# A four-layer attention kernel: where VectorE splits the context, and the order of block 0's masks, block 1's chain and the unit vectors

## The chip, the cores and the metric

The kernel runs on the 8 cores of one Trainium2 chip. Each core computes one of the 8 sequences by itself; nothing is exchanged. The metric is the device time in microseconds (us) of the slowest core; lower is better. Engines: TensorE (PE, with its weight loads PEld), VectorE (DVE), ScalarE (ACT), GpSimd (POOL) and SyncE (SP), which issues the DMAs.

## What is computed

The reference runs four layers on `x` (8, 256, 128), each with attention to the same context `ctx` (8, 512, 96). Cut to what matters here:

```
layer 0:  h += attention(ln(h), ln(h)); h += attention(ln(h), ctx)        # 16 heads of 64
          h += (lin * gelu(gate)) @ w_ff2
layer 1:  text = ln(x @ W_text); audio_p = ctx @ W_audio                  # one head of 128
          x = ln(softmax(text @ ln(audio_p).T / sqrt(128)) @ audio_p @ W_out + x)
layer 2:  x = ln(x) attended to itself; x += attention(ln(x), ctx)        # 16 heads of 8
          x += gelu(ln(x) @ w1.T) @ w2.T
layer 3:  q = rotate(rms(x) @ wq); k, v = ctx @ wkv; k = rotate(k)        # 16 heads of 8
          q = q / |q|; k = k / |k|
          x += softmax(q @ k.T * sqrt(8)) @ v @ wout
```

## The kernel before, in words

Everything is in float32. A sequence has 256 rows, held as two blocks of 128 (block 0 and block 1). Products that need it are computed as three products of a high and a low part (fp32r), so operands such as the context are split into `ctx_hi` and `ctx_lo`. PE writes PSUM banks; ACT and DVE copy out of them. A bank is used again only after its reader has signalled, and every use has its number in a table (FILL).

The program is a row of phases: self0 and cross0 (layer 0), self2 and cross2 (layer 2), l3a and l3b (layer 3, block 0 and block 1). Between and inside them run chains of small steps (`start`, `audio`, `mid0`, `mid1`, `keys2`, `keys3`, `mid2`, `mid3`, `end`), listed in STEPS. The table PARTS, written by hand, says where the steps of the chains stand: a row (chain, block, first step, step after the last, from, to) spreads those steps over the phase's own steps from..to. Each engine runs through the same table (`run_parts`) and emits its share of each step, so a move in PARTS moves a step on PE, ACT, DVE and POOL at once. Every engine works in program order.

- self0: per step, PE computes the scores of a pair of heads (L1217), DVE their negated maxima (L2112), ACT the exponentials (L1596), PE turns them (L648), ACT and DVE copy (L1338, L2130), PE multiplies with the values (L1253); ACT copies the scale (L1338), DVE scales (L2145). ACT copies each pair's next keys and queries (`pair_keys`), for which PE's next scores wait. Inside this phase stand the steps of `start` and `audio`. The context arrives turned in the bank `heads_out`; ACT copies it twice, to `ctx_hi` and to `ctx_t`, and DVE subtracts (L1700) and frees the bank, which the phase's first head outputs need.
- cross2 works in 32 units, in two blocks of four quads. For each unit PE computes scores (L1129) only to find maxima (DVE, L2112). After four, DVE puts the shift into the queries (L2121, L2122), PE turns them (L648), ACT copies four masks (L1338), and from then on PE computes shifted scores keys by queries (L1153, into the `turned` banks), ACT takes exponentials (L1616) and PE multiplies with the values (L1169). The first shifted product stands 7 steps behind the maxima; these 7 steps are the lead. The masks of a block are the turned queries, copied per head from a bank by ACT and DVE; the table QUERY_MASKS gives them to the steps qt, qm1, qm2, qm3 of a chain.
- Chain `mid2` of a block: t (PE turns self2's heads), heads_nat (DVE, L1823 and L1824), nat_t (PE, ACT copies), wo (PE L737, DVE adds L1735), m2_t (PE, ACT), stats, q (PE L818, DVE L2018), high (ACT copies the queries' high part), low (DVE, L1784), qt (PE turns), masks. Chain `keys3` turns layer 3's keys in four pieces, kt0 to kt3, each copied by ACT.
- Chain `mid3` of a block: t, nat_t, wo, stats, hat, m3_t, up, hidden (ACT, gelu), down, rms_t, squares, q, qrope (DVE), root (for block 0 ACT's square root between two table loads, L1579; for block 1 POOL's power), unit (DVE, L2079 and L1833), high (DVE, L2086), low (L1784), qt, masks.
- l3a and l3b have 8 units of two products each (L1198); ACT takes exponentials of 1024 columns (L1625), PE multiplies with the values (L1169).

PE also runs products into banks that nobody reads: `idle_products` (L662, counts in IDLE_PRODUCTS) and, in the lead, `products_ahead` (L667). In the profile one float32 product shows as two records.

Of the kernel before, what the change touches and what calls it, by code (L numbers as in the profile page):

```python
# [20 lines left out]
T, C = 512, 96  # L21
# [29 lines left out]
class Attention:  # L51
# [96 lines left out]
    "start": "stats hat ln1 ctx v1 v3 bo1",  # L148
# [82 lines left out]
def in_order(text):  # L231

    pieces = []
    for at, word in enumerate(text.split()):
# [10 lines left out]
    ("self0", [("start", 0, "ctx", "v1", 0, 1), ("start", 0, "v1", None, 2, 5), ("audio", 0, None, "ahat", 4, 5),  # L245
# [10 lines left out]
    ("", in_order("keys3.kt0 mid2.high mid2.low mid2.qt")),  # L256
    ("cross2", [("mid2", 0, "qm1", None, 0, 1), ("keys3", 0, "kt1", None, 0, 3), ("mid2", 1, None, "qm1", 3, 13),
                ("mid2", 1, "qm1", "qm2", 14, 15), ("mid2", 1, "qm2", None, 16, 17),
# [66 lines left out]
def bank_read(key):  # L325
    return f"{bank_name(key)}_bank_read"
# [11 lines left out]
def enter():  # L338
# [40 lines left out]
    ("mid3", 1, "nat_t"): 1, ("mid3", 0, "rms_t"): 1, ("mid3", 1, "m3_t"): 1, ("mid3", 0, "qt"): 5, ("mid3", 1, "down"): 2,  # L379
    ("self0", "start"): 0, ("cross0", "start"): 0, ("self2", "start"): 6, ("cross2", "start"): 2, ("l3a", "start"): 2, ("l3b", "start"): 4,  # L380
# [31 lines left out]
def program(nc, A, y_out):  # L412

    ctx = ExitStack()
    with ctx:
# [230 lines left out]
        def _(pe):  # L646
# [59 lines left out]
            def split_ready(name):  # L706

                pe.wait_ge(sem["late_split"], LATE_SPLITS.index(name) + 1)
# [134 lines left out]
            def chain(name, s):  # L843
# [22 lines left out]
                elif name == "audio":  # L866

                    yield "audio"
                    split_ready("waudio")  # L870
# [390 lines left out]
            def attention(ph):  # L1261
# [8 lines left out]
                if ph.shifted:  # L1270
# [3 lines left out]
                    for step in range(ph.steps):  # L1274
# [10 lines left out]
                        if step == ph.lead and ph.per_quad == 4:  # L1285
                            products_ahead(4)
# [47 lines left out]
        def _(act):  # L1334
# [103 lines left out]
            def chain(name, s):  # L1438
                if name == "start":
# [9 lines left out]
                    copy(ctx_hi[s][0:C, :], bank_of(key)[0:C, :]).then_inc(sem["ctx_high"], 1)  # L1449
                    copy(ctx_t[:, :], bank_of(key)[0:C, :]).then_inc(sem["ctx_high"], 1)  # L1450
# [238 lines left out]
        def _(dve):  # L1689
# [145 lines left out]
            def chain(name, s):  # L1835
                xs = x[0]
                if name == "start":
# [6 lines left out]
                    yield "ctx"  # L1844

                    dve.wait_ge(sem["ctx_high"], 2)
                    key = name, s, "ctx"
# [641 lines left out]
```

## Time and profile before

| | us |
|---|---|
| median of 3 runs | 277.45 |
| the runs | 276.85, 277.45, 294.51 |
| the profiled execution | 276.38 |
| its span, first to last instruction of the slowest core (core 4) | 274.5 |
| spans of the 8 cores | 271.4 to 274.5 |

The profile is one execution. Times in rows count from the start of the span of the core shown, core 4 unless another is named. A row of the timeline has the start, the duration, the engine, the line, the operation, what it writes and reads (bank and buffer numbers left out), the shapes, how many instructions are merged into it, and in brackets the idle time of the engine before it with what ended it.

### The profile page before, as it was taken

To read this page: it belongs to the slowest core of one execution; us is meant where nothing else is said; L and a number is where in the kernel's file an instruction comes from. 1 tells how busy PE (TensorE), PEld (TensorE's weight loads), DVE (VectorE), ACT (ScalarE), POOL (GpSimd) and SP (SyncE) were. 2 spreads that over 40 slices of the span, in tenths; PEclk is the share of its full clock that TensorE was granted. 3 is DMA by queue.
4 is the path that set the end of the run, shared out by engine and by line. 5 is a ranking of instruction groups with operands and counts; after the bars stand their busy time and mean duration, and the time that the engine had idled before them with its cause. 6 is when DMAs were issued, how large, how long until landed. Compare 5 with 4: busy or idle time off the path is not lost. (4 is left out here: it accounts for less than half of the span.)

```text
span 274.5 us, 5554 instructions; the slowest of 8 cores (271.4 to 274.5 us)
## 1 busy us (share of the span) xinstructions
PE 251.5 (92%) x1982; PEld 169.5 (62%) x1982; DVE 164.1 (60%) x431; ACT 169.8 (62%) x420; POOL 59.9 (22%) x91
## 2 busy tenths in 40 slices
PE   7988999999999999999999988998899998668994
PEld 6566566574555545558997876665765555555662
DVE  2056567744765556662655578974789883668622
ACT  2286855445666676764455245996679888467781
POOL 3488811021000000000101169981000001004000
PEclk9999999999999999999999999999999999999998
DMA  6999000000000000000000000000000000000000
GB/s 148 278 328 333 23 0 4 0 2 0 0 0 4 0 0 2 0 2 2 0 2 0 2 0 0 2 0 4 0 4 0 2 2 0 2 0 4 0 4 22
DMA packets 2637, 8.08 MB, mean 29 GB/s; under 512 B 273, under 2 KB 1138, under 8 KB 2354
## 3 DMA queue, kind: packets, MB, share of 16 engines
q1 hardware_dynamic: 2610, 7.72, 9.5%
q8 instruction: 17, 0.28, 0.4%
q14 instruction: 10, 0.08, 0.1%
HBM read 7.59 MB, written 0.13 MB: 28 GB/s over the span
## 5 line engine op out<-in xcount | busy, mean ns | idle before, releaser
L2112 DVE TENSOR_REDUCE nmax<-scores 128x1 f32<-128x512 f32 (+1 forms) x84 | 56.0, 686 | 19.0 <-PE scores L1217 9.8
L1596 ACT ACTIVATE probs<-scores,nmax 128x256 f32<-128x256 f32 (+1 forms) x48 | 27.5, 579 | 7.1 <-DVE nmax L2112 7.1
L2230 POOL TENSOR_TENSOR rstd<-var_eps,minus_half 128x2 f32<-128x2 f32 (+1 forms) x7 | 5.3, 764 | 118.8 <-DVE var_eps L1713 118.8
L648 PEld LDWEIGHTS turned<-first,probs 128*128 128x128 f32 x192 | 20.5, 140 | 14.7 <-issue 9.3
L1616 ACT ACTIVATE probs_t<-turned 128x512 f32<-128x512 f32 x48 | 26.6, 595 | 3.5 <-PE turned L1153 2.6
L1338 ACT ACTIVATE probs_t<-turned 128x512 f32<-128x512 f32 x24 | 14.3, 598 | 20.5 <-PE turned L648 20.3
L648 PE MATMUL turned<-first,probs 128*128 128x128 f32 x192 | 26.6, 280 | 0.4 <-ACT probs L1596 0.3
L1253 PE MATMUL heads_out<-probs_t,values 128*64 128x256 f32 x168 | 21.2, 387 | 0.2 <-ACT probs_t L1338 0.2
L2145 DVE TENSOR_TENSOR out_t<-heads_out,scale_t 128x256 f32<-128x256 f32 x14 | 5.9, 425 | 24.9 <-ACT scale_t L1338 24.9
L1338 ACT ACTIVATE query_masks<-scores 32x128 fp32r<-32x128 f32 x64 | 17.1, 267 | 5.9 <-PE scores L648 5.3
L1217 PE MATMUL scores<-pair_keys,pair_queries 64*128 64x512 f32 x48 | 18.0, 640 | 0.1
L2130 DVE COPY probs_t<-turned 128x512 f32<-128x512 f32 x24 | 16.3, 681 | 0.0
L1253 PEld LDWEIGHTS heads_out<-probs_t,values 128*64 128x64 f32 x168 | 10.9, 136 | 8.3 <-ACT probs_t L1338 2.4
L1129 PE MATMUL scores<-keys_t,query_masks 128*128 128x512 f32 x32 | 14.7, 464 | 0.7 <-DVE query_masks L1813 0.4
L1153 PE MATMUL turned<-query_masks,keys_t 128*128 128x512 f32 x32 | 14.1, 446 | 1.1 <-ACT probs_t L1616 1.0
L665 PE MATMUL scores<-wq 128*128 128x128 f32 x100 | 13.8, 277 | 1.1 <-DVE heads_nat L1824 0.7
L665 PEld LDWEIGHTS scores<-wq 128*128 128x128 f32 x100 | 12.5, 192 | 1.7 <-DVE heads_nat L1824 0.9
L1217 PE MATMUL scores<-pair_keys 64*128 64x256 f32 x48 | 9.9, 445 | 2.3 <-ACT pair_keys L1338 2.3
L1169 PE MATMUL heads_out<-probs_t,keys 128*9 128x128 f32 x320 | 11.9, 273 | 0.0
L2236 POOL TENSOR_TENSOR rstd<-var_eps,minus_half 128x1 f32<-128x1 f32 x4 | 2.2, 546 | 40.0 <-DVE var_eps L1720 40.0
L1625 ACT ACTIVATE probs_t<-scores 128x1024 f32<-128x1024 f32 x8 | 8.2, 1023 | 4.0 <-PE scores L1198 4.0
L2325 POOL TENSOR_TENSOR k_norm<-k_squares,minus_half 128x64 f32<-128x64 f32 x1 | 10.6, 10580 | 0.1
(349 smaller groups left out, 562.2 us busy)
## 6 DMA issues: line engine op xcount, KB each, us to landing
kept<-kept_dram SPq DMA_DIRECT2D x1, 1536.0 KB, 23.5
kept<-kept_dram SPq DMA_DIRECT2D x1, 1024.0 KB, 16.7
rows<-rows_dram SPq DMA_DIRECT2D x1, 960.0 KB, 11.0
keys<-late_dram SPq DMA_DIRECT2D x1, 528.0 KB, 9.5
values<-qk_dram SPq DMA_DIRECT2D x2, 256.0 KB, 4.9
values<-qk_dram SPq DMA_DIRECT2D x1, 512.0 KB, 6.9
wq<-wq_dram SPq DMA_DIRECT2D x1, 512.0 KB, 12.9
k<-k_dram SPq DMA_DIRECT2D x1, 384.0 KB, 13.9
```

The costliest lines, as they stand in the source:

```text
L648: return nc.tensor.transpose(out, in_, ident)
L665: nc.tensor.matmul(SC[2][:, 0:P], part["wq2"][:, 0:P], part["wq2"][:, P:2 * P], start=True, stop=True)
L1129: last = nc.tensor.matmul(bank[:, k * S:k * S + ph.keys], q_mask[:, h, of_block(block)], keys_t[ph.name][:, g, 0:ph.keys], start=True, sto ...
L1153: nc.tensor.matmul(PT[n % 2][:, :], keys_t[ph.name][:, g, kb * P:(kb + 1) * P], q_mask[:, 4 * g:4 * g + 4, of_block(block)], start=True, s ...
L1169: last = nc.tensor.matmul(quad_bank(ph, quad)[32 * i:32 * i + E2 + 1, 0:P], v_heads[ph.name[:2] if ph.direct else ph.name][:, kb, 4 * g + ...
L1217: last = nc.tensor.matmul(SCORE_BANKS[(2 * step + i) % 4][:, n * S:n * S + ph.keys], queries[rows, qb * P:(qb + 1) * P], keys_of[rows, :], ...
L1253: last = nc.tensor.matmul(outputs_bank(ph, g)[w * i:w * i + w, 0:S], v_first[ph.name][:, kb, h * E0:(h + 1) * E0], probs_t[:, h % ph.slots ...
L1338: return nc.scalar.activation(out, in_, ACT.Copy, scale=scale)
L1596: last = nc.scalar.activation(out, src, ACT.Exp, bias=nmax[:, h * QB + qb:h * QB + qb + 1], accum_out=sums[:, qb, h:h + 1])
L1616: nc.scalar.activation(ring[:, v % RING, :], PT[ph.at("turned_banks", v) % 2][:, :], ACT.Exp).then_inc(sem["attention_exp"], 1)
L2112: nc.vector.tensor_reduce(nmax[:, at:at + width], src, AX.X, ALU.max, negate=True).then_inc(sem["attention_max"], 1)
L2130: nc.vector.tensor_copy(turned_place(ph, u), turned_in_bank(ph, 1)).then_inc(sem["attention_copied1"], 1)
```

## The change

Four things change.

1. The step `split` is new in the chain `start`, after v3. ACT copies the context only once, to `ctx_t`, and that copy frees the bank. In `split`, DVE casts `ctx_t` to `ctx_hi` and subtracts. PE's audio products, the first to read the two parts, wait for the semaphore `context_split`.
2. Ahead of cross2, block 0's high, low and qt stand before `keys3.kt0`. In cross2, kt2 and kt3 move from steps 1 and 2 to 3 and 4; block 1's chain up to qt starts at step 6 in place of 3, its qm1 stands at 15 in place of 14 and its qm2 at 17 in place of 16. The four `products_ahead` before the first shifted product go.
3. Between cross2 and l3a, block 0's unit, high and low stand right behind root, before block 1's down; block 0's qt stands before block 1's rms_t; block 1's squares move into l3a. In l3a, block 1's q stays at step 0, unit, high and low at step 5 in place of 6, qt at 5 in place of 7; its qm1 stays at 7. Block 0's qm3 comes behind block 1's qrope.
4. Idle products: nat_t of block 1 (1), m3_t of block 1 (1), before l3a (2) and before l3b (4) go; qt of block 0 has 1 in place of 5 and down of block 1 has 1 in place of 2.

```diff
 PARTS = [
...
-    ("", in_order("keys3.kt0 mid2.high mid2.low mid2.qt")),
...
+    ("", in_order("mid2.high mid2.low mid2.qt keys3.kt0")),
...
                     yield "audio"
+                    pe.wait_ge(sem["context_split"], 1)
                     split_ready("waudio")
...
                         if 0 < step < ph.lead:
                             products_ahead(1)
-                        if step == ph.lead and ph.per_quad == 4:
-                            products_ahead(4)
                         if v >= 0:
                             shifted_scores(ph, v)
...
                     act.wait_ge(sem[filled(key)], FILL[key])
-                    copy(ctx_hi[s][0:C, :], bank_of(key)[0:C, :]).then_inc(sem["ctx_high"], 1)
-                    copy(ctx_t[:, :], bank_of(key)[0:C, :]).then_inc(sem["ctx_high"], 1)
+                    copy(ctx_t[:, :], bank_of(key)[0:C, :]).then_inc(sem[bank_read(key)], 1)
...
-                    yield "ctx"
-
-                    dve.wait_ge(sem["ctx_high"], 2)
-                    key = name, s, "ctx"
-                    low_part(ctx_lo[s][0:C, :], bank_of(key)[0:C, :], ctx_hi[s][0:C, :]).then_inc(sem[bank_read(key)], 1)
                     yield "v3"
                     value_copy((name, s, "v3"))
+                    yield "split"
+                    dve.wait_ge(sem[bank_read((name, s, "ctx"))], FILL[name, s, "ctx"])
+                    then(nc.vector.tensor_copy(ctx_hi[s][0:C, :], ctx_t[:, :]))
+                    low_part(ctx_lo[s][0:C, :], ctx_t[:, :], ctx_hi[s][0:C, :]).then_inc(sem["context_split"], 1)
```

DVE in self0 before, behind the maxima of the second step (`nmax`: maxima; `probs_t`: turned exponentials; `inv`, `rinv`: inverse sums):

```order
L2112 TENSOR_REDUCE nmax<-chain_bank 128x2
L2130 COPY probs_t<-turned 128x512
L1700 TENSOR_TENSOR ctx_lo<-heads_out,ctx_hi 96x512
L2137 RECIPROCAL inv<-sums 128x2x2
L2138 COPY rinv<-inv 128x256
L2112 TENSOR_REDUCE nmax<-scores 128x2 x2
```

and now, two steps later, where the values of v3 are copied:

```order
L2127 COPY probs_t<-turned 128x512
L2142 TENSOR_TENSOR out_t<-heads_out,scale_t 128x256
L1771 COPY values<-queries_m 128x512
L1846 CAST ctx_hi<-ctx_t 96x512
L1698 TENSOR_TENSOR ctx_lo<-ctx_t,ctx_hi 96x512
L2134 RECIPROCAL inv<-sums 128x2x2
L2135 COPY rinv<-inv 128x256
L2109 TENSOR_REDUCE nmax<-scores 128x2
L2109 TENSOR_REDUCE nmax<-chain_bank 128x2
```

The subtraction has left its place between the second step's copy and the next maxima; a cast and a subtraction stand in front of the maxima of the sixth scores.

PE at the end of cross2's lead before (`heads_out<-wq`: a product nobody reads; `queries_m`: block 1's chain; `turned<-query_masks`: the first shifted product):

```order
L648 MATMUL queries_m<-first,heads_nat 128x128
L1129 MATMUL scores<-keys_t,query_masks 128x512
L670 MATMUL heads_out<-wq 128x128 x2
L648 MATMUL scores<-first,out_t 128x128
L670 MATMUL heads_out<-wq 128x128
L737 MATMUL queries_m<-kept,out_t 128x128
L1129 MATMUL scores<-keys_t,query_masks 128x512
L670 MATMUL heads_out<-wq 128x128
L648 MATMUL queries_m<-first,x 128x128
L1129 MATMUL scores<-keys_t,query_masks 128x512
L670 MATMUL heads_out<-wq 128x128 x4
L1153 MATMUL turned<-query_masks,keys_t 128x512
```

and now:

```order
L670 MATMUL heads_out<-wq 128x128 x2
L648 MATMUL scores<-first,out_t 128x128
L670 MATMUL heads_out<-wq 128x128
L1130 MATMUL scores<-keys_t,query_masks 128x512
L670 MATMUL heads_out<-wq 128x128
L648 MATMUL queries_m<-first,out_t 128x128 x4
L1130 MATMUL scores<-keys_t,query_masks 128x512
L1154 MATMUL turned<-query_masks,keys_t 128x512
L648 MATMUL queries_m<-first,heads_nat 128x128
L1130 MATMUL scores<-keys_t,query_masks 128x512
L1154 MATMUL turned<-query_masks,keys_t 128x512
L737 MATMUL queries_m<-kept,out_t 128x128
```

Block 1's products `heads_nat`, `kept` and `x` have moved behind the first shifted product, and the four idle products in front of it are gone.

DVE ahead of l3a before (`xhat` with `q_norm`: unit vectors of block 0; `x<-queries_m`: block 1's residual; `xz<-queries_m`: block 1's norm; `query_masks`: block 0's masks):

```order
L2073 TENSOR_TENSOR xhat<-xhat,xz 128x128
L1735 TENSOR_TENSOR x<-queries_m,x 128x128
L2048 TENSOR_SCALAR xz<-queries_m,first 128x128
L2079 RECIPROCAL q_norm<-q_norm 128x16
L1833 TENSOR_TENSOR xhat<-xhat,q_norm 128x128
L2086 CAST out_t<-xhat 128x16x16
L1784 TENSOR_TENSOR out_t<-xhat,out_t 128x16x8
L2051 TENSOR_TENSOR xhat<-x 128x128
L2052 TENSOR_REDUCE moments<-xhat 128x1
L2053 TENSOR_SCALAR var_eps<-moments 128x1
L1813 CAST query_masks<-chain_bank 32x128 x6
```

and now:

```order
L2070 TENSOR_TENSOR xhat<-xhat,xz 128x128
L2076 RECIPROCAL q_norm<-q_norm 128x16
L1831 TENSOR_TENSOR xhat<-xhat,q_norm 128x128
L2083 CAST out_t<-xhat 128x16x16
L1782 TENSOR_TENSOR out_t<-xhat,out_t 128x16x8
L1733 TENSOR_TENSOR x<-queries_m,x 128x128
L1811 CAST query_masks<-chain_bank 32x128 x2
L2045 TENSOR_SCALAR xz<-queries_m,first 128x128
L1811 CAST query_masks<-chain_bank 32x128 x4
L2048 TENSOR_TENSOR xhat<-x 128x128
L2049 TENSOR_REDUCE moments<-xhat 128x1
L2050 TENSOR_SCALAR var_eps<-moments 128x1
```

The reciprocal and the unit vectors stand before block 1's residual and norm, and block 1's squares behind block 0's first six masks.

## Rows read from the trace of the kernel before

**Rows 1.** The page, busy time, share of the span and instructions of each engine.

```profile
PE 251.5 (92%) x1982; PEld 169.5 (62%) x1982; DVE 164.1 (60%) x431; ACT 169.8 (62%) x420; POOL 59.9 (22%) x91
```

**Rows 2.** Timeline of self0, third and fourth scores (start, us, engine, line, what).

```profile
21.36 0.69 DVE L1700 TENSOR_TENSOR ctx_lo<-heads_out,ctx_hi 96x512 fp32r<-96x512 f32 x1 [2.62 <-ACT ctx_t L1338]
...
23.18 0.47 ACT L1596 ACTIVATE probs<-scores,nmax 128x256 f32<-128x256 f32 x1 [1.25 <-DVE nmax L2112]
...
24.79 0.45 PE L1217 MATMUL scores<-pair_keys 64*128 64x256 f32 x1 [0.80 <-ACT pair_keys L1338]
```

**Rows 3.** Timeline from the end of self2 to cross2's first scores.

```profile
189.19 0.29 DVE L2152 COPY out_t<-heads_out 128x128 f32<-128x128 f32 x1 [0.19 <-PE heads_out L1169]
...
190.68 0.29 DVE L1784 TENSOR_TENSOR out_t<-xhat,out_t 128x128 fp32r<-128x128 f32 x1 [1.21 <-ACT out_t L1338]
191.03 0.66 PE L648 MATMUL chain_bank<-first,out_t 128*128 128x128 f32 x4 [0.87 <-DVE out_t L1784]
...
192.49 0.70 PE L1129 MATMUL scores<-keys_t,query_masks 128*128 128x512 f32 x2 [0.35 <-DVE query_masks L1813]
```

**Rows 4.** Timeline of cross2's lead, to the first exponential.

```profile
197.64 0.30 PE L648 MATMUL queries_m<-first,heads_nat 128*128 128x128 f32 x1 [0.67 <-DVE heads_nat L1824]
...
197.98 0.28 ACT L1338 ACTIVATE out_t<-queries_m 128x128 f32<-128x128 f32 x1 [1.72 <-PE queries_m L648]
...
200.14 1.05 PE L670 MATMUL heads_out<-wq 128*128 128x128 f32 x8
200.95 0.47 PE L1153 MATMUL turned<-query_masks,keys_t 128*128 128x512 f32 x1
...
201.46 1.08 ACT L1616 ACTIVATE probs_t<-turned 128x512 f32<-128x512 f32 x2 [1.13 <-PE turned L1153]
```

**Rows 5.** Windows: length, busy us (instructions) by engine, PE clock, DMA share, GB/s.

```profile
193.00:201.00 8.00, 7.07 (x53) 6.28 (x51) 6.40 (x13) 4.56 (x12) 0.00 (x0) 1.00 0.00 0
205.00:209.00 4.00, 3.96 (x44) 2.31 (x44) 3.81 (x10) 3.38 (x11) 0.00 (x0) 1.00 0.00 0
```

**Rows 6.** Timeline between cross2 and l3a.

```profile
234.77 0.49 PE L665 MATMUL scores<-wq 128*128 128x128 f32 x2 [0.67 <-DVE heads_nat L1824]
...
243.47 0.20 ACT L1579 ACTIVATE q_norm<-q_squares 128x16 f32<-128x16 f32 x1
...
244.49 0.24 DVE L2079 RECIPROCAL q_norm<-q_norm 128x16 f32<-128x16 f32 x1
...
245.09 0.29 DVE L2086 CAST out_t<-xhat 128x256 fp32r<-128x256 f32 x1
...
247.29 0.70 PE L1198 MATMUL scores<-query_masks,keys_t 128*128 128x512 f32 x2 [0.42 <-DVE query_masks L1813]
```

**Rows 7.** Timeline of self0, fifth to seventh step.

```profile
36.42 0.69 DVE L2112 TENSOR_REDUCE nmax<-scores 128x2 f32<-128x512 f32 x1
...
37.50 0.47 ACT L1596 ACTIVATE probs<-scores,nmax 128x256 f32<-128x256 f32 x1
...
40.22 0.42 DVE L2145 TENSOR_TENSOR out_t<-heads_out,scale_t 128x256 f32<-128x256 f32 x1 [1.92 <-ACT scale_t L1338]
...
45.92 0.45 PE L1217 MATMUL scores<-pair_keys 64*128 64x256 f32 x1 [0.64 <-ACT pair_keys L1338]
```

**Rows 8.** Timeline of l3a's last scores and l3b's first.

```profile
254.43 0.73 PE L1198 MATMUL turned<-query_masks,keys_t 128*128 128x512 f32 x2
...
257.54 0.70 PE L1198 MATMUL scores<-query_masks,keys_t 128*128 128x512 f32 x2
```

**Rows 9.** Core 0: two windows (columns as rows 5), and one line's products.

```profile
5.00:6.00 1.00, 0.00 (x0) 0.00 (x0) 0.60 (x2) 0.00 (x0) 0.26 (x1) 1.00 1.05 326
...
9.00:10.00 1.00, 1.00 (x2) 0.08 (x1) 0.00 (x0) 0.58 (x1) 0.23 (x1) 0.50 0.92 304
...
8.74 1.92 PE L762 MATMUL scores<-values,xz 128*128 128x512 f32 x2
...
12.76 1.02 PE L762 MATMUL heads_out<-values,xz 128*128 128x512 f32 x2
```

More of the change, by code:

```diff
@@ L147 @@
 STEPS = {
-    "start": "stats hat ln1 ctx v1 v3 bo1",
+    "start": "stats hat ln1 ctx v1 v3 split bo1",
     "audio": "audio astats ahat audio_t",
@@ L244 @@
     ("", [("start", 0, None, "ctx", 0, 1000)]),
-    ("self0", [("start", 0, "ctx", "v1", 0, 1), ("start", 0, "v1", None, 2, 5), ("audio", 0, None, "ahat", 4, 5),
+    ("self0", [("start", 0, "ctx", "v1", 0, 1), ("start", 0, "v1", "split", 2, 4), ("start", 0, "split", None, 3, 5), ("audio", 0, None, "ahat", 4, 5),
                ("audio", 0, "ahat", "audio_t", 7, 8)]),
@@ L255 @@
     ("self2", [("keys3", 0, "krope", "kt0", 0, 1), ("mid2", 0, None, "stats", 15, 19), ("mid2", 0, "stats", "high", 18, 20)]),
-    ("", in_order("keys3.kt0 mid2.high mid2.low mid2.qt")),
-    ("cross2", [("mid2", 0, "qm1", None, 0, 1), ("keys3", 0, "kt1", None, 0, 3), ("mid2", 1, None, "qm1", 3, 13),
-                ("mid2", 1, "qm1", "qm2", 14, 15), ("mid2", 1, "qm2", None, 16, 17),
+    ("", in_order("mid2.high mid2.low mid2.qt keys3.kt0")),
+    ("cross2", [("mid2", 0, "qm1", None, 0, 1), ("keys3", 0, "kt1", "kt2", 0, 1), ("keys3", 0, "kt2", None, 3, 5),
+                ("mid2", 1, None, "qm1", 6, 15), ("mid2", 1, "qm1", "qm2", 15, 16), ("mid2", 1, "qm2", None, 17, 18),
                 ("mid3", 0, None, "hidden", 26, 39)]),
@@ L378 @@
     ("mid2", 0, "qt"): 2,
-    ("mid3", 1, "nat_t"): 1, ("mid3", 0, "rms_t"): 1, ("mid3", 1, "m3_t"): 1, ("mid3", 0, "qt"): 5, ("mid3", 1, "down"): 2,
-    ("self0", "start"): 0, ("cross0", "start"): 0, ("self2", "start"): 6, ("cross2", "start"): 2, ("l3a", "start"): 2, ("l3b", "start"): 4,
+    ("mid3", 0, "rms_t"): 1, ("mid3", 0, "qt"): 1, ("mid3", 1, "down"): 1,
+    ("self0", "start"): 0, ("cross0", "start"): 0, ("self2", "start"): 6, ("cross2", "start"): 2, ("l3a", "start"): 0, ("l3b", "start"): 0,
 }
```

10 rows, old and new, of the table PARTS are left out of this document.

## The prediction

> **What bounds the kernel now.** I read the page first, then the timeline of the stages the change touches, then busy time by stretch. TensorE (PE) is busy 92% of the span [rows 1], but that is an average: the shares of the three compute engines are high because they hand work round in loops, and in each touched stage a wait ends last that isn't PE's own work. The reader should look at the bracket at the end of a timeline row: the idle time before it and who ended it. In the first self-attention (self0) PE waits 0.80 us at 24.79 for ScalarE's (ACT's) pair_keys; behind that stands VectorE (DVE), which came late to the maxima because it had waited 2.62 us for ACT's second copy of the context before it could split it [rows 2]. At the start of cross2 PE waits for the turned queries of block 0: DVE waits 1.21 us for ACT's high parts, which ACT copies only behind a copy of keys [rows 3]. In cross2's lead, the steps before its first shifted product, PE and DVE wait for each other over block 1's chain [rows 4]; DVE is busy 6.40 of 8 us there, against 3.81 of 4 us later [rows 5]. Ahead of l3a, DVE computes block 0's unit vectors behind block 1's residual and norm, though their square root is long there [rows 6].
>
> **The context split (self0).** Gone from ACT: the copy to ctx_hi, queued ahead of ctx_t. Gone from DVE at that place: its wait and the 0.69 us subtraction [rows 2]. DVE then reaches the maxima when their scores are ready, and ACT's exponentials, which waited 1.25 us for them, move up by more than the 0.80 us that PE waited. So PE gains 0.80; I take 0.9, as the heads' products before it also start from an earlier reciprocal. Added: a cast and a subtraction on DVE two steps later, in front of the maxima at 36.42. The subtraction is the 0.69 of before. No row casts 96x512 from SBUF. The ends are 0.29, a cast of half the columns, and 0.69, the subtraction of the same size [rows 2, 6]; below nothing it can't be, since it is an instruction more. The nearest row is the cast; I take 0.45, for twice its columns. So the maxima come about 1.15 later. The first of them was over at 37.11 and its exponential started at 37.50 [rows 7]: 0.4 is hidden, 0.75 is not. It goes through ACT's scale copy, for which DVE already waits 1.92 at 40.22, through the audio statistics behind it on DVE, to PE's wait of 0.64 for pair_keys at 45.92 [rows 7], which grows. PE's new wait for the split costs nothing: the audio products stand at the end of that step, behind the maxima that DVE does after the split. Sum -0.9 + 0.75 = -0.15; by the two ends of the cast -0.3 to +0.1; if only the loss lands +0.75, if the loss is hidden -0.9.
>
> **The start and lead of cross2.** Three moves, one sum.
> (a) Block 0's queries go ahead of key turning on PE and ACT. DVE has still to copy the last quad (189.19, 0.29), so the low part starts near 189.48 in place of 190.68, 1.2 sooner, and PE's turning near 189.83 in place of 191.03 [rows 3]. The first key turning, which now stands behind it on PE with two idle products, eats 0.1: the scores start at 191.4, 1.1 sooner than 192.49.
> (b) From the first scores to the first shifted product the lead takes 200.95 - 192.49 = 8.46. Out of it go four idle products (0.81 from 200.14 to 200.95) and PE's 0.67 wait for heads_nat [rows 4], since block 1's chain starts three steps later. Its three single products (heads, output, residual) also leave, like the one of 0.30 at 197.64, and so does what PE idles besides: it is busy 7.07 of 8 [rows 5], so 0.93 idle, of which 0.67 is counted. An estimate of 1.0, from three times 0.25 and 0.26. Together 2.5: the lead takes 6.0 and the first exponential of cross2, at 201.46 [rows 4], comes 1.1 + 2.5 = 3.6 sooner. The two key turnings that move from steps 1 and 2 to steps 3 and 4 are copied by ACT before then, which has nothing else to do in the lead.
> (c) What left the lead runs later, where engines are full. ACT takes over two copies like the 0.28 at 197.98 [rows 4]: +0.56, so by ACT at most 3.0 stays. By DVE: it can win the 1.1, the 1.6 it was idle in the lead (8 less 6.40) and, from the rows behind, 0.2 a stretch [rows 5], 3.0 as well. Then the chain's hand-overs. Block 1's chain is t, nat_t, wo, m2_t, q, high, low, qt, masks, each on another engine than the last; four of them are new in the full stretch. PE's observed wait at such a place is 0.67 in the lead; in the full stretch other work covers part, and I take 0.25 each: +1.0. Sum -3.6 + 0.56 + 1.0 = -2.0. Ends: -3.0 with no stall, 0 with twice three.
> Behind step 18 the order is unchanged, so what is won stays to the end of cross2.
>
> **Ahead of and in l3a.** One idle product stood between heads_nat and its turning, after the wait, so it was in the chain: 0.33 of the row at 234.77, gone. The other removed idle products run before waits that end later; they cost nothing now and win nothing. The square root ends at 243.67; DVE's reciprocal came at 244.49, behind the residual and the norm, and now follows the root: 0.77 sooner [rows 6]. Both make 1.1 at the first scores (247.29). In l3a part is handed back: DVE now copies block 0's masks ahead of block 1's squares and in pieces between its rotation, so the unit vectors of block 1 come no sooner, while PE turns them one step earlier, ahead of the last scores. Those scores started at 254.43 [rows 8] and would by the sum start 1.1 sooner; instead PE waits for the vectors, until about 255.2, and they start 0.8 after the old time. The four idle products before l3b that are gone and masks already made win it back: the first scores of l3b go from 257.54 [rows 8] to about 256.9. Sum -0.6; ends -1.1 (nothing handed back) and +0.3 (the wait is a whole exponential longer).
>
> **Sum.** The profiled execution took 276.38 (span 274.5 and 1.9 around it). 276.38 - 0.15 - 2.0 - 0.6 = 273.6. The two lower runs shown, 276.85 and 277.45 (the median), lie 0.5 and 1.1 above the profiled one; on their scale, adding 0.8, I forecast 274.4.
>
> **Rivals.**
> 1. Nothing stalls. For it: DVE's order now puts more maxima between the hand-overs, and ACT's and DVE's bounds both say 3.0. Against: PE runs in order and PE was busy 3.96 of 4 us there and DVE 3.81. The cross2 term becomes -3.0: 272.6, or 273.4 on the scale of the runs. Only with the other two terms at their better ends does it pass 2%.
> 2. The lead's gain is handed back. For it: DVE and PE were nearly saturated behind the lead [rows 5], so the work moved in costs its full length. Against: the four idle products are gone for good. Term -0.5: 275.1, or 275.9.
> 3. PE's clock falls before l3a. Core 0 shows what that costs: after a second with no matmul the granted clock stood at 0.50, the lower level, 1.2 GHz, and the product of L762 took 1.92 against 1.02 at 1.00, 2.4 GHz [rows 9]. Here the idle products between block 0's chain and l3a go, some 1.5 us of busy PE. Three microseconds at half clock would take 1.5 from PE: 275.1, or 275.9. Against: the products that count stay, spread over the stretch.
> The Trainium skill, "TensorE: Matmul & The Clock Gate", section "HAM oscillation — how this bites in real kernels", has it that gaps in PE's work send the clock back to half. By that rule taken strictly the sum would be 275.1 rather than 273.6; the rows of core 0 show the mechanism, none shows it at this place.
> 4. Slower: block 1's queries come too late in cross2. Place: turned at step 14 in place of 11, with its masks wanted by the scores of step 16. Every hand-over of the nine then stalls PE as heads_nat did, 0.67 [rows 4]: 9 x 0.67 = 6.0 on top of -0.15 - 3.0 - 0.6, which makes 278.6, or 279.4. From 0.42 a hand-over it is slower than before. For it: two steps of margin in place of five. Against: at that depth DVE has maxima to do between.
>
> **How the numbers follow.** Chances: forecast 0.45, rival 1 0.20, rival 2 0.15, rival 3 0.12, rival 4 0.08. The forecast's own ends, half a microsecond to either side of each of three terms, give 272.9 to 275.9. The range goes from 271.8 (rival 1 with the better end of one other term) to 277.0 (rivals 2 and 3 together, almost no gain); it leaves out rival 4 and a tail on the fast side, under 2 in 10. About what a measurement of this kernel can tell from no change is 2%, 271.9 to 283.0: faster than that 0.06 (the tail of rival 1), slower 0.02 (rival 4 with worse stalls), within 0.92.
>
> **What would show it.** Right: DVE's row of ctx_lo gone from 21 us and PE's 0.80 wait gone at 24.8; a longer PE wait than 0.64 before the scores near 45; first scores of cross2 about 1.1 and its first exponential about 3.6 sooner, counted from the end of self2's outputs, and the end of cross2 about 2.0 sooner; the reciprocal right behind the root; a PE wait ahead of the turning inside l3a. Wrong: a lead as long as before; PE waits of over 0.4 at each step of block 1's chain; a granted clock under 1.00 between 233 and 250 on any core; or the maxima near 36 us not moving, which would mean that the split costs nothing.

## The result, and the profile after

The changed kernel took 294.05 us (median of 4 runs: 292.57, 293.78, 294.33, 303.03), the kernel before beside it 285.98 (276.85, 277.45, 294.51, 294.74); the ratio is 1.0624, 95% interval [1.0578, 1.0671]. That number isn't the change. In the profiled run of the changed kernel two pairs of cores ran at a granted clock of 0.81 for 160 us, and the slowest core is one of these; in each of its other three runs at least one pair had a mean clock of 0.80 to 0.89 and ended at 288 us or later. Two of the four runs of the kernel before took about as long (294.51 and 294.74); their clocks are not on record. All ratios and times further down are of runs in which no pair of cores had such a clock. By these, beside the kernel before on two later occasions, the changed kernel is at 0.9963 [0.9934, 0.9993] and 0.9956 [0.9927, 0.9985].

The profiled execution, 294.33 us, by core (span, mean granted clock):

```profile
core 0: 271.5 us, clock 0.978
core 1: 270.5 us, clock 0.987
core 2: 289.9 us, clock 0.893
core 3: 290.3 us, clock 0.881
core 4: 271.1 us, clock 0.980
core 5: 270.7 us, clock 0.972
core 6: 289.7 us, clock 0.893
core 7: 292.6 us, clock 0.873
```

Cores 2, 3, 6 and 7 are about 19 us late. Windows of core 7 (columns as [rows 5]):

```profile
8.00:10.00 2.00, 2.00 (x12) 1.02 (x10) 0.00 (x0) 1.19 (x2) 0.85 (x1) 1.00 0.97 312
...
12.00:14.00 2.00, 1.53 (x10) 0.93 (x9) 0.69 (x1) 1.50 (x7) 0.71 (x1) 0.81 1.00 239
...
20.00:100.00 80.00, 79.79 (x415) 48.34 (x415) 43.73 (x101) 43.68 (x124) 17.68 (x37) 0.81 0.10 37
...
174.00:176.00 2.00, 2.00 (x21) 2.00 (x20) 1.50 (x7) 1.21 (x4) 0.86 (x2) 1.00 0.00 0
```

The clock goes to 0.81, between its two levels of 1.2 and 2.4 GHz, in the window that begins at 12 us. The first changed instruction, ACT's copy to ctx_t, stands later, at 17.71 on this core (18.56 on core 4, below). The Trainium skill, "TensorE: Matmul & The Clock Gate", section "Seeing it yourself", names a peak-current limiter that takes a whole die to 13/16 of the clock when three of its cores run dense matmuls.
Core 4 kept 1.00 from 12 to 235 us, so the rows that follow are its own. Self0 on core 4, timeline:

```profile
18.56 0.60 ACT L1337 ACTIVATE ctx_t<-heads_out 96x512 f32<-96x512 f32 x1
...
22.23 0.48 PE L1218 MATMUL scores<-pair_keys 64*128 64x256 f32 x1
...
33.34 0.41 DVE L1846 CAST ctx_hi<-ctx_t 96x512 fp32r<-96x512 f32 x1
33.78 0.69 DVE L1698 TENSOR_TENSOR ctx_lo<-ctx_t,ctx_hi 96x512 fp32r<-96x512 f32 x1
...
34.80 0.68 DVE L2109 TENSOR_REDUCE nmax<-scores 128x2 f32<-128x512 f32 x1
...
35.52 0.47 ACT L1594 ACTIVATE probs<-scores,nmax 128x256 f32<-128x256 f32 x1 [0.55 <-DVE nmax L2109]
...
36.44 0.60 ACT L1337 ACTIVATE pair_keys<-queries_m 128x512 f32<-128x512 f32 x1
...
37.18 0.30 PE L577 MATMUL queries_m<-waudio_hi,ctx_hi 96*128 96x128 f32 x1
...
43.90 0.45 PE L1218 MATMUL scores<-pair_keys 64*128 64x256 f32 x1 [0.87 <-ACT pair_keys L1337]
```

The scores that waited 0.80 [rows 2] have no bracket now. The cast took 0.41. The exponential that waited for nothing [rows 7] now waits 0.55 for the maxima, and self0's last scores, at 43.90, wait 0.87 in place of 0.64. ACT's copy of pair_keys comes later with the exponentials, and PE's audio products, which write the bank `queries_m` that this copy reads, start behind it, at 37.18.

Cross2 on core 4, timeline from block 0's low part to the first exponential:

```profile
187.36 0.28 DVE L1782 TENSOR_TENSOR out_t<-xhat,out_t 128x128 fp32r<-128x128 f32 x1
...
187.70 0.66 PE L648 MATMUL chain_bank<-first,out_t 128*128 128x128 f32 x4
...
189.16 0.70 PE L1130 MATMUL scores<-keys_t,query_masks 128*128 128x512 f32 x2
...
194.95 0.47 PE L1154 MATMUL turned<-query_masks,keys_t 128*128 128x512 f32 x1
...
195.46 0.60 ACT L1614 ACTIVATE probs_t<-turned 128x512 f32<-128x512 f32 x1 [0.60 <-PE turned L1154]
...
195.59 0.30 PE L648 MATMUL queries_m<-first,heads_nat 128*128 128x128 f32 x1 [0.17 <-DVE heads_nat L1822]
```

DVE's wait of 1.21 [rows 3] is gone; the lead takes 194.95 - 189.16 = 5.79 in place of 8.46 [rows 3, 4]; PE's wait for heads_nat is 0.17 in place of 0.67. Part of that comes back behind the lead. The windows from the first shifted product to the last, core 4, the kernel before first and the changed one second:

```profile
200.95:231.70 30.75, 28.96 (x311) 16.96 (x310) 24.54 (x65) 26.37 (x65) 1.50 (x4) 1.00 0.01 2
...
194.95:227.17 32.22, 29.94 (x313) 17.55 (x313) 25.84 (x68) 27.12 (x67) 1.50 (x4) 1.00 0.01 2
```

The stretch is 1.47 us longer: PE is busy 0.98 us more, as it now runs block 1's products there, and idle 0.49 us more.

Ahead of and in l3a on core 4, timeline:

```profile
238.74 0.20 ACT L1577 ACTIVATE q_norm<-q_squares 128x16 f32<-128x16 f32 x1
...
239.04 0.25 DVE L2076 RECIPROCAL q_norm<-q_norm 128x16 f32<-128x16 f32 x1 [2.15 <-ACT q_norm L1577]
...
240.33 1.11 PE L648 MATMUL chain_bank<-first,out_t 128*128 128x128 f32 x4 [1.58 <-DVE out_t L1782]
...
242.31 1.19 PE L1199 MATMUL scores<-query_masks,keys_t 128*128 128x512 f32 x2 [0.66 <-DVE query_masks L1811]
...
248.32 1.24 DVE L1811 CAST query_masks<-chain_bank 32x128 fp32r<-32x128 f32 x4
...
249.66 1.06 PE L1170 MATMUL chain_bank<-probs_t,keys 128*9 128x128 f32 x32 [0.89 <-issue]
...
251.99 0.66 PE L648 MATMUL queries_m<-first,out_t 128*128 128x128 f32 x4 [0.60 <-DVE out_t L1782]
...
254.03 0.74 PE L1199 MATMUL scores<-query_masks,keys_t 128*128 128x512 f32 x2
```

The reciprocal follows the root at once. But l3a takes 254.03 - 242.31 = 11.72 in place of 257.54 - 247.29 = 10.25 [rows 6, 8]: its first scores last 1.19 in place of 0.70, PE waits 0.89 before a product into chain_bank, which DVE had just finished reading for four masks, and 0.60 for the unit vectors. The first of these is the clock, as windows of the same core show:

```profile
235.00:240.00 5.00, 2.75 (x20) 2.36 (x20) 2.58 (x12) 3.77 (x8) 0.00 (x0) 0.96 0.00 0
240.00:245.00 5.00, 4.01 (x12) 3.13 (x13) 3.31 (x13) 2.43 (x6) 0.00 (x0) 0.50 0.00 0
```

The clock falls at the end of a window in which PE was busy 2.75 of 5 us, and in the next it is at 0.50, the level of 1.2 GHz. In the kernel before it was 1.00 from 225 to 250 us on every core.

### The profile page after: what moved, and what is told of

It reads as the page before. It is cut to its first block and busy times, and to the rows that moved or that the text cites. A ratio compares the mean times of both kernels' runs of the same rounds, so it can differ in the third digit from the quotient of the medians.

```text
span 292.6 us, 5487 instructions; the slowest of 8 cores (270.5 to 292.6 us)
## 1 busy us (share of the span) xinstructions
PE 273.3 (93%) x1948; PEld 182.0 (62%) x1948; DVE 166.1 (57%) x432; ACT 170.7 (58%) x419; POOL 60.0 (21%) x91
## 5 line engine op out<-in xcount | busy, mean ns | idle before, releaser
L648 PEld LDWEIGHTS turned<-first,probs 128*128 128x128 f32 x192 | 24.1, 155 | 16.9 <-issue 12.2
L648 PE MATMUL turned<-first,probs 128*128 128x128 f32 x192 | 30.5, 311 | 0.0
L1254 PE MATMUL heads_out<-probs_t,values 128*64 128x256 f32 x168 | 25.3, 445 | 0.1
L1218 PE MATMUL scores<-pair_keys,pair_queries 64*128 64x512 f32 x48 | 21.4, 753 | 0.0
L1254 PEld LDWEIGHTS heads_out<-probs_t,values 128*64 128x64 f32 x168 | 12.3, 154 | 10.7 <-ACT probs_t L1337 2.7
L1337 ACT ACTIVATE scale_t<-heads_out 128x256 f32<-128x256 f32 x14 | 5.4, 388 | 12.5 <-PE heads_out L648 12.2
L665 PE MATMUL scores<-wq 128*128 128x128 f32 x74 | 11.1, 291 | 0.4 <-DVE x L1733 0.4
L1218 PE MATMUL scores<-pair_keys 64*128 64x256 f32 x48 | 10.5, 451 | 0.7 <-ACT pair_keys L1337 0.7
L1337 ACT ACTIVATE pair_keys<-queries_m 128x512 f32<-128x512 f32 x15 | 8.9, 596 | 3.4 <-PE queries_m L778 1.9
L1218 PE MATMUL chain_bank<-pair_keys,pair_queries 64*128 64x512 f32 x16 | 10.7, 753 | 0.0
```

Of the source, the lines that this page charges most:

```text
L648: return nc.tensor.transpose(out, in_, ident)
L665: nc.tensor.matmul(SC[2][:, 0:P], part["wq2"][:, 0:P], part["wq2"][:, P:2 * P], start=True, stop=True)
L1218: last = nc.tensor.matmul(SCORE_BANKS[(2 * step + i) % 4][:, n * S:n * S + ph.keys], queries[rows, qb * P:(qb + 1) * P], keys_of[rows, :], ...
L1254: last = nc.tensor.matmul(outputs_bank(ph, g)[w * i:w * i + w, 0:S], v_first[ph.name][:, kb, h * E0:(h + 1) * E0], probs_t[:, h % ph.slots ...
L1337: return nc.scalar.activation(out, in_, ACT.Copy, scale=scale)
```

## The experiments

Spans aren't compared between cores, since self0's third scores start anywhere from 16 to 20 us. So each trace is cut at PE's own rows, counted from those scores (before: 19.57 on core 4; the expectations call them the second): to cross2's first scores (L1129), to its first shifted product (L1153; the lead), to its last, to l3a's first scores (L1198), to l3b's first, to the end. Medians, us, over the eight cores of the profiled execution; line numbers shift by a few:

| kernel | scores | lead | shifted | to l3a | l3a | rest | sum |
|---|---|---|---|---|---|---|---|
| before | 173.03 | 8.47 | 30.76 | 15.59 | 10.25 | 17.00 | 255.06 |
| e1_again (changed) | 171.42 | 5.81 | 32.20 | 15.31 | 11.72 | 17.03 | 253.47 |
| e2_idle_back | 171.31 | 5.80 | 32.20 | 14.88 | 12.30 | 17.00 | 253.50 |
| e3_before_less_idle | 172.94 | 8.47 | 30.75 | 17.29 | 11.31 | 16.99 | 257.77 |
| e4_order_alone | 172.96 | 8.47 | 30.75 | 14.88 | 12.28 | 16.97 | 256.33 |
| e5_keepers | 171.41 | 5.80 | 32.20 | 14.68 | 11.38 | 17.03 | 252.53 |
| e6_keep_qm3 | 171.38 | 5.81 | 32.19 | 14.69 | 10.39 | 17.02 | 251.51 |
| e7_split_cross2 | 171.41 | 5.80 | 32.21 | 15.59 | 10.25 | 17.00 | 252.25 |
| e8_split_alone | 172.69 | 8.47 | 30.76 | 15.59 | 10.25 | 17.02 | 254.77 |
| e9_idle_in_wait | 171.39 | 5.81 | 32.21 | 14.68 | 10.39 | 17.02 | 251.50 |
| e10_four_back | 171.37 | 6.56 | 32.11 | 15.59 | 10.26 | 16.97 | 252.91 |
| e11_queries_first | 171.66 | 9.08 | 30.76 | 15.59 | 10.26 | 16.99 | 254.34 |
| e12_late_turn | 171.38 | 5.80 | 32.21 | 14.68 | 10.59 | 16.96 | 251.64 |

**e1_again and e13_again2: the changed kernel as it is.** No edit.

> The changed kernel, unchanged, run again beside the kernel before. In the first comparison all four of its runs had at least one pair of cores at a granted clock of 0.81 from about 12 to 172 us, and those cores ended near 290 us; two of four runs of the kernel before had it too. Theory A, the 0.81 stretch has nothing to do with the change, since on those cores it sets in at 12 to 13 us, before the first changed instruction at about 20 us: then some runs of this kernel stay free of it and end with all cores at 268 to 273 us, which makes 271 to 275 us, and runs of the kernel before have it about as often. Theory B, the change brings it on: then all or nearly all runs of this kernel stand at 289 us or more, and fewer of the kernel before. Among cores free of it both expect spans of 268.8 to 272.8 us, against 271.4 to 274.5 before.

> The changed kernel unchanged once more, on whatever chip it falls. So far the kernel before had the 0.81 stretch in 3 of 26 runs on one chip, 5 of 17 on a second and 10 of 17 on a third, and the changed kernel in all 4 runs of the first comparison and 2 of 12 beside the 3 of 26. Theory A (the chip decides, not the change): both kernels have it about equally often in this call, and without it the changed kernel is at 0.993 to 0.998 of before. Theory B (the change brings it on): the changed kernel has it at least twice as often as the kernel before.

Measured: e1 275.45 us median beside 276.50 of the kernel before, ratio 0.9963 [0.9934, 0.9993]; e13 275.06 beside 276.61, ratio 0.9956 [0.9927, 0.9985]. A pair of cores with a mean clock under 0.90 was in 2 of 12 runs beside 3 of 26 of the kernel before, and in 5 of 12 beside 11 of 17. Theory B falls: the kernel before had it more often in e13, and about as often in e1. It goes with the occasion, not with the change. Each occasion was another chip, so chip and time can't be told apart, and what brings it on was not found. In the profiled execution of e1 no core had it, and yet its cores differ from each other: the way to l3a takes 14.68 to 16.20 us, against 15.58 or 15.59 on all eight before. Windows of core 2 (16.20) and core 3 (14.68) in e1:

```profile
236.00:240.00 4.00, 3.68 (x14) 2.89 (x13) 2.57 (x10) 1.29 (x4) 0.00 (x0) 0.50 0.00 0
...
236.00:240.00 4.00, 2.11 (x15) 1.68 (x15) 1.62 (x6) 3.37 (x7) 0.00 (x0) 1.00 0.00 0
```

Core 2 is at 0.50 from 236 to 248 us; core 3, which runs the same program 3.6 us earlier, is at 1.00 throughout. The metric takes the slowest of 8 cores, so it tends to take the longest fall.

**e3_before_less_idle: the idle products alone.**

```diff
-    ("mid3", 1, "nat_t"): 1, ("mid3", 0, "rms_t"): 1, ("mid3", 1, "m3_t"): 1, ("mid3", 0, "qt"): 5, ("mid3", 1, "down"): 2,
+    ("mid3", 0, "rms_t"): 1, ("mid3", 0, "qt"): 1, ("mid3", 1, "down"): 1,
...
-    ... ("l3a", "start"): 2, ("l3b", "start"): 4,
+    ... ("l3a", "start"): 0, ("l3b", "start"): 0,
```

> The kernel before with the table of idle products of the changed kernel, and no other edit; the four products in cross2's lead stay. Theory C: the granted clock falls to 0.50 for 3 to 14 us ahead of and in l3a on most cores, and the stretch from cross2's last shifted product to l3b's first scores, 25.84 us before, grows by 0.5 to 2 us although an idle product of 0.33 us goes out of its chain. Rival, the fall needs the new order: the granted clock stays at 1.00 and the stretch gets 0 to 0.4 us shorter.

Measured: ratio 1.0095 [1.0062, 1.0128]. The way to l3b is 28.6 us at the median (17.29 + 11.31) in place of 25.84, and 26.2 to 29.5 by core. Core 3, windows:

```profile
232.00:236.00 4.00, 2.57 (x23) 1.78 (x15) 2.08 (x9) 2.17 (x6) 0.00 (x0) 1.00 0.02 4
236.00:240.00 4.00, 3.35 (x13) 2.67 (x14) 2.91 (x12) 0.83 (x2) 0.54 (x1) 0.55 0.00 0
240.00:244.00 4.00, 3.05 (x13) 2.46 (x12) 0.62 (x3) 3.37 (x8) 0.00 (x0) 0.50 0.00 0
```

Theory C holds, at more than the 0.5 to 2 us expected: products that nobody reads are worth up to 3.6 us here because they keep the clock. The rule of the Trainium skill that the prediction cited ("TensorE: Matmul & The Clock Gate", "HAM oscillation — how this bites in real kernels") is that gaps in PE's work send the clock to half. The trace agrees in direction. But the length of one gap doesn't tell it here: in the 9 us ahead of this fall no gap of PE was longer than 0.79 us, and core 3 of e1 kept 1.00 through one of 1.57. With the idle products back in the table (e2, next) the clock is back, and with the new order alone (e4) it stays; which of the removed products it needs was not tested apart.

**e2_idle_back: the changed kernel with the table's idle products as before.** The edit of e3 the other way round.

> The changed kernel with all idle products that the table lists as before (nat_t and m3_t of block 1, five in place of one at block 0's qt, two at block 1's down, two ahead of l3a, four ahead of l3b); the four products ahead of cross2's first shifted product stay out. Theory C, the fall of the granted clock to 0.50 ahead of and in l3a comes from the removed idle products and costs time: the granted clock on cores without the 0.81 stretch stays at 1.00 from 225 to 255 us, the time from cross2's last shifted product to l3a's first scores falls from 14.7 to 16.2 us to about 14.4 (15.6 of before less the 1.1 forecast), l3a's first scores to l3b's first go from 11.4 to 12.0 us to about 10.8, and spans of such cores fall by 1 to 2 us to 268 to 270. Rival: the new order of the chains lets the clock fall whatever is in the table; then the clock is at 0.50 there as well and spans stay at 270 to 271.5, or rise by the 0.3 of the idle product that stands in the chain.

Measured: ratio 0.9951 [0.9928, 0.9974], no better than the kernel as changed. The clock stays, but for one core of eight at 0.73 from 228 to 232 us, and the spread is gone (14.88 on seven). But l3a took 12.30, not 10.8. Timeline of core 0:

```profile
252.13 1.16 PE L665 MATMUL scores<-wq 128*128 128x128 f32 x8
253.05 0.70 PE L1199 MATMUL scores<-query_masks,keys_t 128*128 128x512 f32 x2
```

The four idle products ahead of l3b now stand in the chain, since the masks they used to cover are ready: 0.92 us.

**e5_keepers: of those, only the ones ahead of l3a.**

```diff
+    ("mid3", 0, "rms_t"): 1, ("mid3", 1, "m3_t"): 1, ("mid3", 0, "qt"): 5, ("mid3", 1, "down"): 2,
...
+    ... ("l3a", "start"): 2, ("l3b", "start"): 0,
```

> The changed kernel with the idle products ahead of l3a as before (one at m3_t of block 1, five at block 0's qt, two at block 1's down, two at l3a's start), but none at nat_t and none ahead of l3b, where the trace of the run with all of them back shows that they stand in PE's chain (0.92 us ahead of l3b, 0.33 at nat_t). Theory C: granted clock 1.00 from 225 to 255 us; from cross2's last shifted product to l3a's first scores 14.6 us on every core, where the unchanged kernel has 14.7 to 16.2; l3a to l3b 11.4; sum 26.0 against 26.0 to 27.9; time 0.5 to 1.0 us under the changed kernel's median, 0.99 of before. Rival, the half clock costs nothing since PE waits anyway: sum as in the unchanged kernel, ratio 0.996.

Measured: ratio 0.9867 [0.9823, 0.9911], sum 252.53: 0.94 less than the changed kernel at the median, 1.0 less on the worst core (253.5 for 254.5), since two of eight cores still took 15.6 to l3a. l3a 11.38, as expected.

**e6_keep_qm3: DVE reads chain_bank sooner.** On top of e5:

```diff
-             ("mid3", 1, "qrope", "unit", 2, 3), ("mid3", 0, "qm3", None, 2, 3),
+             ("mid3", 0, "qm3", None, 2, 3), ("mid3", 1, "qrope", "unit", 2, 3),
```

> The same as the kernel with the idle products ahead of l3a kept, and block 0's qm3 in front of block 1's qrope again, as before. Theory D: what l3a lost, 1.1 us of idle PE in front of the second product into chain_bank, comes from DVE, which reads that bank for the last four masks only behind the rotation; with qm3 in front the idle time is gone, l3a takes 10.3 in place of 11.4 us, and the time falls by about 1 us more, ratio about 0.987. Rival: the wait moves on, to the unit vectors (the rotation comes 1.2 us later on DVE, POOL's power behind it), and l3a stays at 11.2 us or more; ratio about 0.991.

Measured: l3a 10.39 on every core (11.38); ratio 0.9874 [0.983, 0.9918]. Core 2, timeline:

```profile
243.43 2.51 DVE L1811 CAST query_masks<-chain_bank 32x128 fp32r<-32x128 f32 x8
...
244.81 0.70 PE L1199 MATMUL scores<-query_masks,keys_t 128*128 128x512 f32 x2 [0.29 <-DVE query_masks L1811]
...
246.04 1.06 PE L1170 MATMUL chain_bank<-probs_t,keys 128*9 128x128 f32 x32
...
248.41 0.66 PE L648 MATMUL queries_m<-first,out_t 128*128 128x128 f32 x4 [0.65 <-DVE out_t L1782]
```

The eight masks stand in one piece and the product into chain_bank waits for nothing. Theory D holds: the move of qm3 behind qrope cost 1.0 us. The profile of the changed kernel could name it only as "issue"; who had last read the bank told it. The wait for the unit vectors stayed, 0.65. The ratio is no better than e5's, and the clock fits that: cores 0, 1 and 3 took 15.4 to l3a. Core 0, windows:

```profile
228.00:232.00 4.00, 2.72 (x13) 2.10 (x12) 1.77 (x8) 1.54 (x6) 0.50 (x1) 0.78 0.02 4
232.00:236.00 4.00, 3.57 (x20) 3.00 (x20) 3.05 (x13) 1.18 (x4) 0.04 (x1) 0.80 0.00 0
```

**e9_idle_in_wait and e14_both: idle products in a wait that is there anyway.** On top of e6, with a count of 2:

```diff
                 yield "nat_t"
+                idle_products((chain, s, "nat_ahead"))
                 filled_and_read((chain, s, "t"))
```

> The kernel with qm3 in front of qrope and the idle products ahead of l3a kept, and two more idle products of block 1's nat_t in front of PE's wait for heads_nat (0.77 us idle there), so that they stand in no chain. Theory C: on cores 0, 1 and 3 of the run before this one the granted clock was 0.55 to 0.59 from 230 to 234 us, which made cross2 to l3a 15.43 in place of 14.68 us; with PE busy in the wait it stays at 1.00 on all cores, cross2 to l3a takes 14.7 and l3a 10.4 us everywhere, sum 25.1 (before: 25.84); ratio about 0.983. Rival, the wait is not what lets the clock fall: some cores at 15.4 or more again, ratio as 0.987.

> The kernel with qm3 in front of qrope, the idle products ahead of l3a and two of them in PE's wait, again, as only two of its six runs were free of the 0.81 stretch. By the traces it should be 3.5 us faster than before (251.5 against 255.06 from self0's second scores to the end): ratio 0.987, against 0.994 for the unchanged one (1.6 us).

Core 0 of e9, timeline:

```profile
227.52 0.61 PE L665 MATMUL scores<-wq 128*128 128x128 f32 x4
228.46 0.30 PE L648 MATMUL queries_m<-first,heads_nat 128*128 128x128 f32 x1 [0.32 <-DVE heads_nat L1823]
```

Measured: all eight cores at a granted clock of 1.00 from 225 to 250 us, 14.68 to l3a and 10.39 in it, on every core to 0.02, in both runs; sum 251.50 and 251.44. Ratio 0.9888 [0.9864, 0.9912] in e9, from only two runs, and 0.9863 [0.9802, 0.9925] in e14, from three; e9 expected 0.983. Beside e14 the changed kernel stood at 0.9956. This version beats both kernels.

**e12_late_turn: block 1's turning as before.** On top of e9:

```diff
-             ("mid3", 1, "unit", "qm1", 5, 6), ("mid3", 1, "qm1", "qm2", 7, 8)]),
+             ("mid3", 1, "unit", "qt", 6, 7), ("mid3", 1, "qt", "qm2", 7, 8)]),
```

> The kernel with two idle products in the wait, and in l3a block 1's unit, high, low at step 6 and qt at 7, as before the change. In the run with qm3 moved, PE idled 0.65 us in l3a for the low part of the unit vectors, ahead of the last scores. Theory: turning behind the last scores takes that wait away, but the masks of block 1 then come behind l3a's last heads, so that PE waits at l3b's first scores for as much; l3a 10.2 to 10.6 in place of 10.4 us. Rival, the move to step 5 is a cost: l3a 9.8 or less.

Measured: l3a 10.59 on every core, 0.2 longer; only two of its runs can be compared, too few for a ratio. Core 5, timeline, l3b's first scores:

```profile
252.83 0.70 PE L1200 MATMUL scores<-query_masks,keys_t 128*128 128x512 f32 x2 [0.80 <-DVE query_masks L1812]
```

The wait for block 1's unit vectors is paid either way, here at l3b's first scores; the earlier step is worth 0.2.

**e4_order_alone: part 3 on the kernel before, idle products kept.**

> The kernel before with part 3 of the change alone (order between cross2 and l3a and in l3a), its idle products as before. Theory C and my forecast of this part: granted clock 1.00 throughout, first scores of l3a 0.8 sooner than before after cross2's last shifted product (14.8 in place of 15.6), l3a about 0.5 longer than 10.25, sum about 0.3 sooner. Rival, the order itself is what costs: clock below 1.00, or l3a longer by 1 us or more at full clock; sum later than before.

Measured: ratio 1.0065 [1.0036, 1.0094], clock 1.00. To l3a 0.71 less, l3a 2.03 more. So the order alone costs 1.3 at full clock, where 0.3 less was expected; the rival, that the order itself costs, holds. Of l3a's 2.03, 0.92 are the idle products ahead of l3b, which now cover nothing (e2 against e5), and 1.0 is qm3 (e5 against e6).

**e7_split_cross2: parts 1 and 2 alone.** Order and idle products between cross2 and the end as before.

> Parts 1 and 2 of the change alone: order and idle products between cross2 and the end as before; the four products in cross2's lead stay out. From the second scores of self0 to cross2's first scores 171.3 us (172.9 before), the lead 5.8 (8.46), from the first to the last shifted product 32.2 (30.75), cross2 to l3b's first scores 25.84 as before; clock 1.00 there. Sum: 1.6 + 2.7 - 1.5 = 2.8 us less than before, ratio 0.990. Rival, what is won in cross2 is given back in the next stretch: cross2 to l3b longer than 26.3 us.

Measured: ratio 0.9853 [0.9813, 0.9893], 272.89 us median; nothing is given back behind cross2. It beats the changed kernel by leaving out its parts 3 and 4.

**e8_split_alone: part 1 alone.**

> Part 1 alone: ScalarE's one copy and VectorE's split later. By the trace of the changed kernel (second scores to the sixth pair's scores 26.0 us against 26.35 to 26.8 of before) 0.3 to 0.8 us less up to the seventh step, and as much at cross2's first scores: 172.9 becomes 172.3; everything behind as before; ratio 0.998. Rival, my forecast: 0.15 less, as 0.75 of 0.9 us is lost again at the maxima of the sixth scores; 172.75, ratio 0.9995. The timing can't tell these apart, the stretch in the trace can.

Measured: ratio 0.9985 [0.9955, 1.0015]; to cross2's scores 172.69, 0.34 less: between the two expectations. The ratio can't tell it from nothing, and the cores lie 0.5 apart in either kernel (172.55 to 173.09, against 172.81 to 173.37), so its size is rough.

**e10_four_back: e7 with the four products ahead of the first shifted one.**

> Parts 1 and 2 with the four products in front of cross2's first shifted product again. My forecast counted them at 0.81 us in the lead: lead 6.6 in place of 5.8; and if engines behind the lead are what limits, part of it is won back there: first to last shifted product 31.4 to 32.2 in place of 32.2. Theory: 0.8 in the lead, 0.4 handed back, 0.4 us slower than without them. Rival 2 as forecast (all that the lead wins is handed back): lead plus stretch 38.0 as without them. Ratio 0.985 to 0.988 either way; the trace decides.

Measured: lead 6.56 (+0.76), the stretch behind it 32.11 (-0.10). Their removal is worth 0.66; hardly anything is handed back, against the 0.4 expected. Ratio 0.9924 [0.9899, 0.9949]. One of its eight cores was at 0.57 from 232 to 236 us, so the order and the idle products of before don't always hold the clock either.

**e11_queries_first: one swap on the kernel before.**

```diff
-    ("", in_order("keys3.kt0 mid2.high mid2.low mid2.qt")),
+    ("", in_order("mid2.high mid2.low mid2.qt keys3.kt0")),
```

> The kernel before with one edit: block 0's high, low and qt of layer 2 in front of keys3.kt0. Forecast (a): cross2's first scores 1.1 us sooner (172.9 becomes 171.8 after the second scores of self0), lead 8.46 as before and the rest as before; ratio 0.996. Rival: the lead grows by what the start wins, since ACT's copies of the turned keys now come into it; ratio 1.000.

Measured: ratio 1.0017 [0.9992, 1.0042]; scores 1.37 sooner, lead 0.61 longer. Core 6, timeline of the lead:

```profile
193.22 0.66 PE L648 MATMUL turned<-first,keys 128*128 128x128 f32 x4 [0.53 <-ACT keys_t L1338]
```

Both were half right: the swap brings 1.4, and the lead takes 0.6 of it back. At the key turning shown PE waits 0.53 for ACT's copy, in place of 0.24 before. In the changed kernel, where kt2 and kt3 stand at steps 3 and 4, no key turning of the lead shows a wait; that move was not tested apart from the others.

## Why the prediction was right or wrong, step by step

- **The time and its class: wrong.** 294.05 is outside 271.8 to 277.0. What failed is the step from the sum to the forecast: I set it on the scale of the "two lower runs shown" and left out the third, 294.51, without a reason, which puts at nothing whatever had made it 17 us longer. What the runs showed in its place: pairs of cores at a granted clock of 0.81, about 19 us late, in both kernels. That the first comparison had it in all four runs of the changed kernel was bad luck, by e1 and e13; what brings it on stays open. On these later occasions 275.45 and 275.06 lie inside the range, and that is in part luck too, as the terms below missed in both directions. The ends of the range don't follow from the terms either: on the scale of the forecast, rival 1 with the split's better end makes 272.7, and rivals 2 and 3 together 277.4.
- **Split, -0.15: right, and small.** -0.34 (e8). Medians of the cores, counted from the third scores: the gain is 1.00 at the sixth scores (14.73 in e8 for 15.73), forecast 0.9; of it 0.65 is lost again by self0's last scores (26.11 for 26.46), forecast 0.75. The cast took 0.41 against 0.45. The path had a place more than the forecast named: 0.49 of the loss comes between the sixth scores and the seventh, where the audio products stand behind the later copy of pair_keys, and 0.16 behind that, at the wait that was named. PE's new wait for the split itself cost nothing, as forecast: the subtraction was over at 34.47 and the first audio product started at 37.18.
- **Start and lead of cross2, -2.0: right, -2.5; the part handed back by luck.** Start -1.28 (e7 against e8) for -1.1; lead -2.67 for -2.5. The four products count as forecast, 0.76 for 0.81 (e10). Handed back +1.45 for +1.56, but not as forecast: I had summed 0.56 of ACT's copies and 1.0 of PE's stalls at hand-overs, and put at nothing the time of the products that PE runs later. By the windows of core 4 these are the larger part, 0.98 of 1.47, and idle time is 0.49; heads_nat's hand-over cost 0.17. Rival 4, late queries, did not happen, and of rival 2 only what the forecast held.
- **Ahead of and in l3a, -0.6: wrong, +1.2** (15.31 + 11.72 against 25.84). The reciprocal's 0.77 came as 0.71 (e4) and the idle product's 0.33 as 0.20 (e2 against e5). Two steps failed. First, "they cost nothing now and win nothing", said of the other removed idle products: without those ahead of l3a the clock falls, which costs 0.94 at the median (e5) and 1.5 on the way to l3a on the worst core (16.20 against 14.68). That is rival 3, to which I gave 0.12 at 1.5 us (its rows show a microsecond without a product, not a second). Second, the 0.5 handed back in l3a (1.1 won at its first scores, 0.6 left at l3b's) was 1.1 (e5: 11.38 against 10.25). I had priced the wait for the unit vectors and put at nothing who reads chain_bank: the bank is 1.0 (e5 against e6), and what is left with the wait for the vectors still there is 0.14 (e6: 10.39 against 10.25).
- **The sum**: -0.34 - 2.50 + 1.19 = -1.65, against -2.75 forecast; measured directly 253.47 - 255.06 = -1.59. The two later occasions give 0.4% less than before; the forecast was about 1%. The slowest core gains less than the median core, since the falls of the clock differ by core: in e1 the worst stands at 254.5, 1.0 above the median.

## What to carry to other kernels

A product that nobody reads is removed only after asking what clock the next stretch will have without it; put into a wait that exists anyway, two of them cost nothing here and the clock held on all eight cores in both executions. When a chain's masks move on an engine, count who else waits for the bank that they are read from. And a ratio of 6% from a few runs says little of a change until the clock and the span of each core are known: here the cores that kept their clock told the rest.

## What was not expected of the hardware

A granted clock of 0.81 from 12 to about 172 us, on four of eight cores in the trace of the first comparison, though PE was as busy behind it as in it (79.79 of 80 us, then 2.00 of 2), and 19 us on the slowest core. By mean clock and span the kernel before had it in 3 of 26, 5 of 17, 10 of 17 and 11 of 17 runs on four later occasions, on four chips. It always takes both cores of a pair (0 and 1, 2 and 3, 4 and 5, 6 and 7), one to three pairs in a run, and which pairs changes from run to run. And the half clock ahead of l3a came on some cores and not on others in one execution of the same program (cores 2 and 3 of e1).
